# One-hot columns of a graph layer built by comparing numbers, and three reorderings of loads

**Profile.** How to read it: one execution, slowest core, us unless ns; L and a number is a source line. 1 busy time by engine, 2 the same in 40 slices (tenths; PEclk the granted TensorE clock), 3 DMA queues, 4 the chain that set the end, 5 groups by cost and what they waited for, 6 DMA issues and landing times.

```text
span 4833.9 us, 88366 instructions
## 1 busy us (share of the span) xinstructions
PE 3940.2 (82%) x19918; PEld 2078.8 (43%) x19918; DVE 3728.3 (77%) x7706; ACT 916.2 (19%) x2096; POOL 2344.4 (48%) x2290
## 2 busy tenths in 40 slices
PE   0003259999999769999997879999996699999976
PEld 0001124444444464444444734444446444444455
DVE  7799666777776567888885768888876678888856
ACT  3000244444444340000000420000003300000024
POOL 6306214655555212666664116666660156666620
PEclk9998789999999989999998989999998899999988
DMA  5000014444444604555556125455544145555560
GB/s 172 13 0 8 25 55 128 130 131 133 128 132 138 206 3 132 156 155 153 156 156 185 66 89 153 152 155 157 155 160 140 51 147 155 153 157 156 159 184 28
DMA packets 298125, 593.25 MB, mean 123 GB/s; under 512 B 86441, under 2 KB 189299, under 8 KB 297515
## 3 DMA queue, kind: packets, MB, share of 16 engines
q1 hardware_dynamic: 201656, 374.22, 23.9%
q0 software_dynamic: 81136, 189.91, 15.1%
q10 hardware_dynamic: 14976, 25.62, 1.4%
HBM read 441.52 MB, written 152.13 MB: 123 GB/s over the span
## 4 chain that ended last, share of the span: by engine, by line
PE 72%; DVE 10%; issue 5%; POOL 5%; DMA 3%; ACT 2%; SPq 2%; DVEq 0%; ACTq 0%; POOLq 0%; PEldq 0%
PE bank L1569 32%; PE bank L1576 32%; PE bank L1550 3%; POOL pos_d L740 2%; DMA split<-dense_d 2%; PE bank L1654 2%; DVE split L1067 2%; POOL accL L735 1%; DVE accL L982 1%; DVE accL L983 1%; SPq L434 1%; PE bank L1629 1%; POOL accL L729 1%; SPq L426 0%; PE bank L1543 0%
## 5 line engine op out<-in xcount | busy, mean ns | idle before, releaser
L807 POOL DMA_INDIRECT rows<-table,listed x1828 | 1788.8, 979 | 968.4 <-DVE accL L1294 498.5
L1240 DVE TENSOR_TENSOR scr<-scr,bank 128x481 f32<-128x481 f32 x2496 | 1628.3, 655 | 622.4 <-PE bank L1569 489.2
L1569 PE MATMUL bank<-RE,split 126*128 126x481 bf16 x5850 | 1514.8, 368 | 50.5 <-DVE split L1229 30.2
L1576 PE MATMUL bank<-RE,split 125*128 125x481 bf16 x5850 | 1512.4, 368 | 0.0
L1569 PEld LDWEIGHTS bank<-RE,split 126*128 126x128 bf16 x5850 | 570.8, 98 | 680.9 <-issue 60.1
L1576 PEld LDWEIGHTS bank<-RE,split 125*128 125x128 bf16 x5850 | 570.9, 98 | 630.1 <-issue 15.3
L577 ACT ACTIVATE scr<-bank,col 128x481 bf16<-128x481 f32 x650 | 430.9, 666 | 507.9 <-PE bank L1550 498.0
L1569 PE MATMUL bank<-scr,split 126*128 126x481 bf16 x1950 | 504.6, 367 | 6.2 <-DVE split L1229 3.8
L1576 PE MATMUL bank<-scr,split 125*128 125x481 bf16 x1950 | 502.0, 366 | 0.0
L583 ACT COPY scr<-bank 128x481 f32<-128x481 f32 x52 | 29.2, 562 | 2405.6 <-PE bank L1576 2390.6
L1294 DVE TENSOR_TENSOR accL<-accL,rows 128x384 f32<-128x384 f32 (+2 forms) x664 | 344.7, 519 | 0.5
(11 more groups left out here) (291 smaller groups left out, 3091.9 us busy)
## 6 DMA issues: line engine op xcount, KB each, us to landing
RE<-ohd SPq DMA_DIRECT2D x395, 601.2 KB
ohd<-scr SPq DMA_DIRECT2D x650, 120.2 KB
rows<-table,listed POOLq DMA_INDIRECT x1828
dense_d<-scr ACTq DMA_DIRECT2D x104, 240.5 KB
accL<-left POOLq DMA_DIRECT2D x40, 625.0 KB, 19.5
table<-accL SPq DMA_DIRECT2D x48, 250.0 KB
split<-dense_d SPq DMA_DIRECT2D x16, 750.0 KB, 27.7
split<-dense_d SPq DMA_DIRECT2D x8, 875.0 KB, 39.3
```

The lines of the kernel that those rows point to most:

```text
L807: nc.gpsimd.indirect_dma_start(ring[:, b * GC + k, :], None, table, bass.IndirectOffsetOnAxis(ap=listed[:, c:c + 1], axis=0)).then_inc(col ...
L1240: nc.vector.tensor_tensor(accM[k % 2], accM[k % 2], G[k % RING][:, 0:CH], ALU.max).then_inc(S["g_used"], 1)
L1569: ins = nc.tensor.matmul(G[k % RING][:, 0:CH], split[0:NP + 1, ORDER[k], q, 0:2 * D], columns_of(k, NP + 1), start=q == 0, stop=q == 2)
L1576: ins = nc.tensor.matmul(SB[:, 0:CH], split[0:NP, ORDER[k], q, D:3 * D], columns_of(k, NP), start=k == 0 and q == 0, stop=k == TILES - 1 a ...
```

**Old kernel.**

| what | value |
|---|---|
| time, median of 3 | 4831.33 us (4830.3 to 4832.23) |
| the profiled execution | 4835.66 us, span 4833.9 us |
| TensorE busy | 3940.2 us, 82% |
| VectorE busy | 3728.3 us, 77% |
| GpSimd busy | 2344.4 us, 48% |
| ScalarE busy | 916.2 us, 19% |
| expanding matmuls (L1550) | 650, 237.4 us |
| Relu of the one-hot (L577) | 650, 430.9 us |
| block numbers (L1067) | 50, 3.41 us each |

**Reference program.**

```python
x, src, dst = ...            # (6250, 64), (206250,), (206250,), dst sorted
h = relu(layernorm(x))
for i in range(4):
    msg = concat([h[src], h[dst]]) @ WM + bM
    s, mean, mean_sq = segment_sum(msg, dst), s / deg, segment_sum(msg * msg, dst) / deg
    mx, mn = segment_max(msg, dst), segment_min(msg, dst)
    agg = concat([mean, mx, mn, std, var, s])
    logD = log(deg + 1)
    h_neigh = concat([agg, agg * logD / 2.5, agg * 2.5 / logD])
    hu = concat([h, h_neigh]) @ WU + bU
    hm = leaky_relu(batchnorm(hu / sqrt(n)) @ Wmix + bmix)
    h = relu(batchnorm(hm + h)) + h
return x + h
```

**Change tried.**

- The code of a dense edge is one bf16 number whose exponent holds the block and whose low bits hold the place; for each block it is clamped to that block's range (a minimum and a maximum in one VectorE instruction, between the steps of the second sort), all 50 are summed by matmuls in one go, turned to integers, masked to seven bits and written to memory as `vd`.
- In the first layer these numbers are loaded with the same row in all 126 partitions, five blocks at a time, and compared with each partition's own number on VectorE. The matmul `expand` and the Relu are gone, and so are the squares. The result is stored for the later layers in pieces of 4820 bytes a partition where it was 962.
- The left-over columns are no longer packed into one list; the first layer's dense stage no longer waits for them (they are fetched from step 132 to 616 there and from 56 to 574 in later layers; before, 58 to 592).
- Sorting works on a place-major layout, and the rows of constants are written by DMA instead of GpSimd memsets.
- Dense results are laid out by column group, and four of five pieces are loaded while the last chunk runs, as soon as the blocks whose space they take are used up.
- In later layers the loads of the next one-hot columns are issued ahead of the weights; ScalarE finishes the first part of the table before it copies the rest. A chunk has 482 nodes.

```diff
-CH = 481
+CH = 482
-M_GROUPS = [(0, 2), (2, 8), (8, 14), (14, 21), (21, HALF)]
+M_GROUPS = [(0, 4, 8), (4, 10, 24), (10, 16, 32), (16, 23, 40), (23, HALF, TILES)]
+COL_SPANS = [(132, 616), (56, 574)]
...
 (sync)
+            def fetch_numbers(c, g, slot):
+                if not isinstance(c, int) or c * GROUPS + g >= 2:
+                    wait(sp, "cmp", c * GROUPS + g - 1)
+                sp.dma_start(VB[slot][0:NP + 1, :].rearrange("p (k n) -> p k n", k=RING),
+                             numbers[g:g + 1, :, ds(c * CH, CH)].to_broadcast([NP + 1, RING, CH])).then_inc(vb_ld[slot], 16)
...
+            def load_dense(l, step):
+                for g, (j0, j1, after) in enumerate(M_GROUPS):
+                    if not step - RING < after <= step:
+                        continue
+                    chunks = NCH - 1 if j1 * 2 * NP <= (NCH - 1) * CH else NCH
+                    wait(sp, "dense_done", (l * NCH + NCH - 1) * TILES + after + RING)
+                    wait(sp, "st_m", (l * NCH + chunks) * 16 + 16)
+                    wait(sp, "st_s", (l * NCH + chunks) * 16 + 16)
+                    r = slice(j0 * 2 * NP, j1 * 2 * NP)
+                    for k, v in enumerate((MT, ST)):
+                        sp.dma_start(v[:, r], dense_d[k, :, r]).then_inc(m_ld[g], 16)
...
                 with sp.If(l > 0):
                     for m in range(BATCHES):
                         store_table(l, m)
+                    for g in range(GROUPS):
+                        fetch(l, 0, g, g + STREAM)
                     load_weights(l)
...
 (scalar)
-                    nc.scalar.activation(OH[:, k % RING, 0:CH], X[k % 2][:, 0:CH], ACT.Relu, bias=oneh).then_inc(S["oh_ready"], 1)
...
 (vector)
+                nc.vector.tensor_scalar(EB[k % EBLK][:, 0:2 * half_w], codeT[:, 0:2 * half_w], 2.0 ** (s - 61), 2.0 ** (s - 62),
+                                        ALU.min, ALU.max).then_inc(S["e_ready"], 1)
...
-                    nc.vector.scalar_tensor_tensor(EB[s % EBLK][:, 0:FC], b1T[:, 0:FC], float(s + 1), loc1T[:, 0:FC],
-                                                   ALU.is_equal, ALU.mult).then_inc(S["e_ready"], 1)
...
+                def compare(g):
+                    b = g % STREAM
+                    dve.wait_ge(vb_ld[g % 2], 16 * (g // 2 + 1))
+                    if g >= STREAM:
+                        dve.wait_ge(S["dense_done"], (g - STREAM + 2) * RING)
+                        dve.wait_ge(oh_st[b], 16 * (g // STREAM))
+                    nc.vector.tensor_scalar(BK[b][0:NP + 1, :], VB[g % 2][0:NP + 1, :], answers[0:NP + 1, :], None,
+                                            ALU.is_equal).then_inc(S["cmp"], 1)
...
 (tensor)
-                    nc.tensor.matmul(X[k % 2][:, 0:CH], EXP[0:89, s % VK, :], R[0:89, s // VK, ds(c * CH, CH)],
-                                     start=True, stop=True).then_inc(S["x_ps"], 1)
```

More of the change, by code:

```diff
@@ L100 @@
 SLOT_COLS = [sum(w for _, _, w in COL_GROUPS[b::RING_G]) for b in range(RING_G)]
[L101 to L122, removed]
+COL_SPANS = [(132, 616), (56, 574)]
+REST = RT * ROUND
 BINS = ROUND + 4
-COUNTING = max(MORE_ITS + 2, P)
+COUNTING = P
 BIG_TILES = -(-(E // (ROUND + 1)) // P)
@@ L358, in build @@
         win_g = [sem(f"window_found{i}") for i in range(5)]
-        oh_st = [sem(f"onehot_stored{i}") for i in range(RING)]
+        oh_st = [sem(f"onehot_stored{i}") for i in range(STREAM)]
+        vb_ld = [sem(f"numbers_loaded{i}") for i in range(2)]
         oh_ld = [sem(f"onehot_loaded{i}") for i in range(STREAM)]
@@ L404, in _, with fetch_after @@
                 sp.dma_start(WAB[r, :, 64 * h:64 * h + 64], WM[:, 0:64, :].rearrange("l k n -> k l n")).then_inc(S["ld_wab"], 16)
-            sp.wait_ge(S["sc_pos"], 16 * TILES)
-            sp.wait_ge(S["ready"], 1)
-            sp.dma_start(XP[:, :, :], pos_d.rearrange("(p t) f -> p t f", t=RT)).then_inc(S["pos_ld"], 16)
+            with nc.allow_non_contiguous_dma(reason="the last columns of a row"):
+                sp.dma_start(vd[:, N:QP], zeros[0:TILES, :]).then_inc(S["vd_st"], 16)
+            sp.wait_ge(S["v_ev"], BATCHES)
+            for h in range(2):
+                for a in range(2):
+                    to = vd[h * VROWS:(h + 1) * VROWS, 0:N].rearrange("k (j a n) -> k j a n", a=2, n=NP)[:, :, a, :]
+                    sp.dma_start(to, V[64 * h + 32 * a:64 * h + 32 * a + VROWS, 0:FC].rearrange("k (j n) -> k j n", n=NP)).then_inc(S["vd_st"], 16)
+            sp.wait_ge(S["vd_st"], 16 * 5)
+            numbers = vd.rearrange("(g k) q -> g k q", k=RING)
+            def fetch_numbers(c, g, slot):
[3 more added lines that the diff above has]
+                             numbers[g:g + 1, :, ds(c * CH, CH)].to_broadcast([NP + 1, RING, CH])).then_inc(vb_ld[slot], 16)
+            def fetch_after(c, g):
+                if g + 2 < GROUPS:
+                    fetch_numbers(c, g + 2, g % 2)
+                else:
+                    fetch_numbers(c + 1, g + 2 - GROUPS, g % 2)
+            for g in range(2):
+                fetch_numbers(0, g, g)
             def load_weights(l):
@@ L448, in _, with blank_rows @@
+            def blank_rows(l):
+                wait(sp, "t_ps", l * HALF + 1)
+                for k in range(3):
+                    sp.dma_start(split[NP:NP + 1, :, k, 0:2 * D],
+                                 blank_row[:, k * 2 * D:(k + 1) * 2 * D].unsqueeze(1).to_broadcast([1, TILES, 2 * D])).then_inc(S["blank"], 16)
             with sp.Fori(0, LAYERS) as l:
+                blank_rows(l)
                 with sp.If(l < 1):
-                    load_weights(l)
-                    k0 = 0
@@ L452, in _ @@
[L452 to L462, removed]
+                    for g in range(GROUPS):
+                        keep(g, g % STREAM)
+                        fetch_after(0, g)
+                        if g < BATCHES:
+                            store_table(l, g)
@@ new lines, in _ @@
+                    load_weights(l)
+                    with sp.Fori(1, NCH - 1) as c:
+                        for g in range(GROUPS):
+                            keep(c * GROUPS + g, g % STREAM)
+                            fetch_after(c, g)
+                    for g in range(GROUPS):
+                        load_dense(l, g * RING)
+                        keep((NCH - 1) * GROUPS + g, g % STREAM)
+                        if g + 2 < GROUPS:
+                            fetch_after(NCH - 1, g)
@@ L518, in _ @@
                 act.sem_inc(S["h_next"])
[L519 to L536, removed]
-                for a in range(2):
-                    act.wait_ge(S["sqv_done"], 2 * h + a + 1)
-                    nc.scalar.copy(R[32:32 + VK, h, a * FC:(a + 1) * FC], sqv[a][32:32 + VK, :]).then_inc(S["hi_r"], 1)
@@ L541, in _ @@
-            squares(0)
-            act.wait_ge(S["places"], 1)
-            act.wait_ge(S["turns_done"], 1)
-            act.wait_ge(S["packed"], 1)
-            with act.Fori(0, RT // 5) as g:
-                _, places = nc.values_load_multi_w_load_instructions(
-                    colo[0:1, ds(g * 5, 5)], engines=[mybir.EngineType.Activation], min_val=0, max_val=COLS,
-                    skip_runtime_bounds_check_because="colo holds numbers of columns up to COLS")
-                for k in range(5):
-                    t = g * 5 + k
-                    wait(act, "flat_done", t + 1)
-                    nc.scalar.copy(flat[:, :, ds(places[k], ROUND)],
-                                   pack[:, ds(t, 1), :].rearrange("p t (k j) -> p (t k) j", k=3)).then_inc(S["flat_done"], 1)
@@ L562, in _, with turned @@
+            act.wait_ge(S["v_ps"], 1)
+            for m, r in enumerate(STEPS):
+                nc.scalar.activation(VI[:, r], bank[m][:, 0:r.stop - r.start], ACT.Copy, scale=scale_v).then_inc(S["v_int"], 1)
+            for m, r in enumerate(STEPS):
+                act.wait_ge(S["v_low"], m + 1)
+                nc.scalar.copy(V[:, r], VI[:, r]).then_inc(S["v_ev"], 1)
             with act.Fori(0, LAYERS) as l:
-                for m in range(BATCHES):
+                def turned(m):
                     j0, n = batch_of(m)
@@ new lines, in _ @@
+            step(nc.vector.tensor_tensor(row_f[:, 0:1], row_f[:, 0:1], row_i[:, 2:3], ALU.add))
+            step(nc.vector.tensor_scalar(row_i[:, 0:1], row_f[:, 0:1], -float(1 << 23), float((127 + 69) << 23), ALU.mult, ALU.add))
+            nc.vector.memset(sums_u[:, :], 0.0)
+            nc.vector.memset(sums_o[:, :], 0.0)
+            nc.vector.memset(sqs_u[:, :], 0.0)
+            nc.vector.memset(sqs_o[:, :], 0.0)
+            nc.vector.nop().then_inc(S["big_added"], 1)
+            nc.vector.nop().then_inc(S["gathered"], 16 * RT)
@@ L883, in _ @@
+            nc.vector.nop().then_inc(S["st_s"], 16)
+            for b in range(STREAM):
+                nc.vector.nop().then_inc(oh_ld[b], 16 * NCH * GROUPS // STREAM)
             for i in range(SEARCHES):
@@ L968, in _, with sort @@
```

(107 more changed lines are left out.)

531 lines of the change are left out of this document (207 added, 324 removed).

**Outcome.** New time over old: 0.9125, so faster.

| | before | after |
|---|---|---|
| time, median | 4831.78 us | 4403.26 us |
| ratio to before | | 0.9125 (95% interval 0.9092 to 0.9158) |
| span of the profiled execution | 4833.9 us | 4401.0 us |

The kernel became 428.5 us faster; 4390 had been forecast, in a range of 4325 to 4480. Where the 432.9 us of the two spans went is read from the starts of the first matmuls on the one-hot columns and of the first transposes of the update. A dense stage is counted from its first product to the end of its last matmul, an update stage to the next first product. The rows of the later layers are those of the second layer; the third and fourth saved 10.3 and 10.0 us in the dense stage, and their updates 24.1 and 24.2 us.

What follows compares the result with a forecast made beforehand. TensorE was taken as the limit in the dense stages, with VectorE nearly co-limiting in the first. Savings of 254 + 114 + 60 + 24 + 15 less 10 and 6 gave 4380 us; with 10 for DMA contention 4390, range 4325 to 4480.

Steps and rivals of the forecast that it cites:

- The forecast was 254: Before the first layer: ranks still near 404 us, first dense matmul near 424 us, 254 us saved.
- The step that failed: First layer's dense stage: TensorE the limit, VectorE nearly co-limiting; 830 us, 114 us saved.
- contention with DMA: Allowance of 10 us on the whole kernel, taking the sum of 4380 to 4390 us.
- 0.7 had been assumed: First layer's dense stage: a 16-bit comparison of 2410 columns takes 0.7 us, half the 1.38 us of f32.
- The expansion's removal: First layer's dense stage: TensorE goes from 4550 matmuls in 944 us to 3900 in 796 us.
- loading dense results within the last chunk: Later layers: TensorE's wait for dense results, until 30 us past the stage's end, shrinks; 20 us saved in each of three.
- The reordered table: Later layers: reordering the table saves about 5 us each.
- 6.5 net: Later layers' dense stages: columns ahead of weights save about 8 us each, less 1.5 for 482 columns.
- as forecast (10): First layer's update: the left rows, finished later, cost about 10 us more than the load did.
- The feared way to slower: First layer: DMA stays at 131 GB/s, stage 1350 us, kernel about 4910 us; chance of slower 0.02.

**Why the prediction was right, and where a step missed.**

The kernel went from 4831.8 to 4403.3 us, and the main cause is that the first layer's dense stage starts 258.7 us earlier: at 419.7 us instead of 678.4. The forecast was 254. Before, the ranks (404 us) were followed by the scatter and reload of the left-over lists (until 525 us), by the second half of the block numbering (83 us on VectorE), the squares and GpSimd's memsets (16 us). Now the numbering takes 46 us in all (50 instructions of 0.97 us where there were 50 of 3.41), stands between the steps of the second sort, and the ranks still come at 407.5 us; the scatter runs beside the dense stage. Making TensorE wait for the lists again moved the start by 74.5 us and the kernel by 69.0, so the start is worth nearly its length. That part, the scatter, is shown by a run; that the numbering, squares and memsets make up the rest is read from the two traces.

The instruction that numbers a block is one source in, one out, all bf16 in SBUF. The Trainium skill ("VectorE: DVE Perf Modes", sections "The perf-mode tier table" and "The TRN2 errata") has such a `tensor_scalar` at four elements a cycle, with a measured fixed term of about 150 cycles at 0.96 GHz; for 3126 elements that is an estimated 0.97 us, and the trace has 0.97.

The step that failed is the length of the first layer's dense stage. It was put at 830 us, because TensorE's 3900 matmuls take about 797 and VectorE would be nearly co-limiting, with 10 us more for contention with DMA; it took 868.8 us, so 79 us were saved and not 114. The 72 us above TensorE's own time lie in three places, counted by the matmuls that are missing in each stretch: 31 us before 600 us, 21 between 600 and 1200, 20 behind. The term that was most mis-sized is the contention that the number loads bring: 10 us were allowed for it and some 34 hang on them. The stage stores the one-hot columns as before and now also reads the numbers, 593 KB each per five steps, and the DMA share went from 0.48 to 0.91. With the number loads cut to 16 of 126 partitions the stage took 835 us and the kernel 4380.6 us (one execution).

Nearly all of these 34 us lay at the two ends. At the start the table's stores, the scatter and the weights are under way at the same time. There TensorE's loss is 22 us of waits for VectorE, and the rest is matmuls at a lower granted clock after such waits (0.57 from 480 to 490 us, mostly idle; 0.89 from 520 to 530, where it was busy throughout and did 45 matmuls and not 51). The scatter's part is small: with the start 74.5 us later, behind the scatter, the stage was 5.4 us shorter. The place of the table's stores in the sync engine's queue is not the cause: issued by ScalarE they left the time at 4403.5 us. The weights' loads, which keep the same queue from 490 to 508 us, were not tried by themselves. In the last chunk the short number loads gained 16 us, but the order of the queue accounts for the loss by itself: the sync engine's loads of dense results, which wait until TensorE has used up the blocks whose space they take, stand ahead of the last numbers; with the same loads behind the numbers the stage ended 22 us earlier and the kernel took 9.1 us less. In the middle the number loads cost 2 us. With half of each comparison left out this stretch won 12 of its 21 us, while VectorE waited 12 us longer for gathered rows; the other 9 us stay open. A comparison of 2410 columns took 0.85 us where 0.7 had been assumed.

The expansion's removal was counted at TensorE's price, 148 us less what VectorE would take back; 79 came. Putting one matmul a step back cost 99 us of its 133 (one execution), so about a quarter of what such a matmul frees is lost. With it back the stage took 968 us, 20 more than in the kernel before: that much the comparisons and number loads cost even beside the old load on TensorE.

In the later layers the sum held by luck and its parts did not. Saved per update were 24.1 to 24.8 us, forecast 25: 20 for loading dense results within the last chunk and 5 for the table, whose first part ScalarE now finishes first. Loading them behind the chunk again cost 11.4 us in the second layer (4436.6 us in all). The other half goes with the larger first pieces, by a reading of the traces that no run tested alone: TensorE waits once and no longer twice (23.1 us before, 12.6 with the loads behind), and it came back from the waits at a granted clock of 0.50 from 2640 to 2660 us, where with the loads behind its one wait ended at 2298 us and the clock was 0.79 from 2300 to 2310 and 1.00 from there on. The reordered table brought nothing: from the start of the layer's first matmuls to the first product it was 17.6 us before and 17.7 us after, both ending in a wait of 10 us for the split rows that VectorE writes. The dense stages of the later layers became 10.0 to 10.9 us shorter, where 6.5 net had been counted for loading the one-hot columns ahead of the weights: the stall of 6.4 to 7.1 us is gone, and TensorE had also returned from it at a lower granted clock (0.60 from 1850 to 1860 us in the kernel before). These 12 us beyond the forecast in three layers, and 5 at the start, made good about half of the 35 us that the first stage missed; that the total came within 13 us of the forecast is luck to that extent.

The first layer's update takes 9.3 us longer, as forecast (10): its left rows arrive 31.6 us after TensorE is ready. The feared way to slower, transfers that stay at the 131 GB/s seen before and stretch the stage to 1350 us, did not come: the stage moves 244 GB/s.

**What to carry to other kernels.**

Work that stands on the chain between a sort and the first matmul was worth nearly its full length here (69 us of 74.5), and taking it off, in part by moving it between the steps of the sort in a form that VectorE runs fast, brought more than all changes to the stages behind it (259 us of 433). Before pricing a removal at the price of the engine that is relieved, count what the others and the DMA engines have left in that stretch, at its ends as well as in its middle: here about a quarter of a freed matmul was lost, and the two ends of the stage together lost 50 us where the middle lost 21. When a load is moved earlier in a queue, look at what now stands behind its waits; the gain was 11 to 12 us in each of three layers, and in the first one it was lost to the numbers behind it.

**What the runs showed of the hardware.**

A bf16 `tensor_scalar` with a value per partition took 845 ns for 2410 columns, and one with two constants 970 ns for 3126; by the same estimate from the Trainium skill ("VectorE: DVE Perf Modes") as above, the first should take 0.78 us, 0.06 less than it did. The cause was not tried.

The place-major layout made the sort's steps faster and its borders dear: a VectorE write of 3200 two-byte values with a large stride took 7.3 and 7.5 us where the contiguous one took 1.8 us in the kernel before, and the predicated copy that turns the order back 14.3 us instead of 3.7. Together with the cheaper steps the two sorts still gained: the steps fell from 131 to 92 us in all, and the three border operations named here rose by 22 us.

In the first layer's middle stretch GpSimd issued a gather every 1.4 us or so whether the DMA share was 0.91 or 0.57 (147 and 149 in 200 us, busy 155.2 and 154.9 us), and from 600 to 1200 us VectorE waited 25.9 and 23.2 us for gathered rows.

TensorE's granted clock was low in its waits and for some microseconds behind them: 0.50 from 2640 to 2660 us in the kernel before, around waits of 13.6 and 9.5 us, and 0.56 from 2450 to 2457 us in the changed one, where it was idle. In the kernel before, three matmuls of the dense stage took 1.36 to 1.41 us right after the stall that ended at 2861 us and 0.78 us five microseconds later.
